# Bias rows spread by matmuls, node degrees taken from the adjacency matmul, the first weight by whole k rows, in a four-layer graph kernel on eight cores

## The edit

b1, b2 and a are loaded as single rows of one partition and spread over the 128 partitions by matmuls with a column of ones (step br, four of them), copied out of PSUM by ScalarE; ScalarE issues these loads and those of gamma and beta. The two columns of the node degrees (H w and the count of H) are appended to the right-hand operand of the matmuls of S, so that the degrees come out as two more columns of the product, and the broadcast loads of the adjacency and VectorE's products and sums over it go away. What is left of the adjacency's own load is one load late in the queue for the row sums of layer 1 (step ra). W1 is loaded and split in four pieces of 128 whole rows of k, and the y1 of tile 0 goes through k outermost, both halves of the output within each k. The matmul that spreads the beta vector has another PSUM bank and waits for t2 of tile 0. SyncE's queue no longer waits before the loads of group 1's columns and W2, with x of tiles 1 to 3 placed among the weights. The whole SCHEDULE is in a new order (its first lines are shown).

```diff
 SCHEDULE = [(step, int(index)) for step, index in (entry.split(".") for entry in """
-S.0 xb.0 xb.1 tx.0 tx.1 h.0 hd.0 w.0 w.1 txe.0 txe.1 w.2 w.3 tx.2 txe.2 h.1 y1.0 relu.0 xb.2 wc.0 st1.0 rs1.0 bv.0 bv.1 y1.1 relu.1 S.1
-gs.0 y1.2 xb.3 bv.2 bv.3 bv.4 tx.3 wa.0 st1.1 rs1.1 txe.3 w.4 w.5 t2.0 w.6 w.7 y1.3 gs.1 t2.1 t2e.0 y2.0 t2e.1 y2.1 relu.2 relu.3 st1.2
-u.0 z1.0 rs1.2 w.8 gs.2 t2.2 st1.3 rs1.3 gs.3 t2.3 u.1 rs2.0 x1.0 t2e.2 z1.1 rs2.1 t2e.3 sb.0 f.0 x1.1 y2.2 w.9 t3.0 sb.1 u.2 z1.2 y2.3
...
+br.0 xb.0 xb.1 h.0 S.0 hd.0 w.0 br.1 rs1.0 tx.0 txe.0 w.1 w.2 br.2 xb.2 w.3 relu.0 wc.0 st1.0 txe.1 y1.0 tx.1 y1.1 h.1 gs.0 w.4 tx.2 w.5
+relu.1 rs1.1 br.3 t2.0 bv.0 txe.2 st1.1 S.1 hd.1 rs1.2 t2e.0 gs.1 w.6 y1.2 tx.3 xb.3 t2.1 bv.1 txe.3 ra.0 y1.3 t2e.1 w.7 bv.2 w.8 y2.0
+relu.2 bv.3 bv.4 wa.0 st1.2 y2.1 u.0 t2.2 relu.3 gs.2 z1.0 st1.3 t2.3 rs2.0 sb.0 y2.2 t2e.2 rs1.3 x1.0 u.1 z1.1 sb.1 gs.3 t2e.3 x1.1 rs2.1
...
-    HT, An, WB, HB = (adjacent[:, k, :, :] for k in range(4))
+    HT = [adjacent[:, g, :, :] for g in range(GROUPS)]
+    HBX = adjacent[:, 2:4, :, :].rearrange("p a c j -> p (a c j)")[:, 0:CH * HX].rearrange("p (c j) -> p c j", j=HX)
+    An = F[:, :, :].rearrange("p c (g j) -> p (c g) j", g=2)
-    RSA, CNT, CNTM, BINV, DEG, DN, DMX, DRC, DIN, DINH, G1 = (per_node[:, k, :] for k in range(11))
+    RSA, CNT, CNTM, BINV, DMX, DRC, DIN, DINH, G1 = (per_node[:, k, :] for k in range(9))
+    WD = per_node[:, 9:11, :].rearrange("p a t -> p (a t)").rearrange("p (t a) -> p t a", a=2)
+    DN, DEG = WD[:, :, 0], WD[:, :, 1]
...
     S_HOME = (0, 3)
-    VEC_HOME = CH - 1
-
+    VEC_HOME = 0
+
+
+    def by_graph(bank2, h):
+        return bank2[:, h, 0:CH * HX].rearrange("p (c i) -> p c i", c=CH)
+
+    BR_HOME = (psB[1], psB[2], psA[3], psB[3])
...
     pieces = []
-    for half in range(2):
-        cols = slice(half * D, (half + 1) * D)
-        for k in (slice(0, 2), slice(2, 4)):
-            pieces.append((by_rows("L0_W1T")[:, k, cols], E4[:, k, cols], W1h[:, k, cols], W1l[:, k, cols], None))
+    for k in range(KD):
+        pieces.append((by_rows("L0_W1T")[:, k, :], E4[:, k, :], W1h[:, k, :], W1l[:, k, :], None))
...
     tx_ps, t1h, t1_sb, xb_ok, u_ok = sems("tx_ps t1h t1_sb xb_ok u_ok")
     r_psB, r_psA, b1_B, b1_A, r_sbB, r_sbA = sems("r_psB r_psA b1_B b1_A r_sbB r_sbA")
...
-        queue.dma_start(HT[:, :, :], ap["adj_T"][:, g * CH:(g + 1) * CH, :]).then_inc(adjT_in[g], 16)
-
-    def load_adjacency(queue, g):
-
-        tiles = slice(g * CH, (g + 1) * CH)
-        queue.dma_start(An[:, :, :], ap["adj"][:, tiles, :]).then_inc(adj_in[g], 16)
-        for h, half in enumerate(halfs):
-            queue.dma_start(WB[half, :, :], ap["adj"][h * C, tiles, :].partition_broadcast(C)).then_inc(adj_in[g], 16)
-
-    ADJ_LOADS = 3
+        queue.dma_start(HT[g], ap["adj_T"][:, g * CH:(g + 1) * CH, :]).then_inc(adjT_in[g], 16)
...
             load_weights(sp, i)
-            if i:
-                load_x(i)
-        sp.dma_start(vec_rows[0:KH, :], ap["L0_gamma"].rearrange("(k p) -> k p", p=P)).then_inc(vec_in, 16)
-        sp.dma_start(vec_rows[KH:2 * KH, :], ap["L0_beta"].rearrange("(k p) -> k p", p=P)).then_inc(vec_in, 16)
-        sp.wait_ge(h_ok, 1)
-        sp.wait_ge(S_ps, 1)
+        load_x(1)
         load_columns(sp, 1)
-        load_adjacency(sp, 1)
-        for dst, name in ((b1_all, "L0_b1"), (b2_all, "L0_b2")):
-            sp.dma_start(dst, ap[name].partition_broadcast(P)).then_inc(b12_in, 16)
-        for i in range(W1_PIECES, W2_PIECES):
+        load_x(2)
+        for i in range(W1_PIECES, W1_PIECES + 2):
             load_weights(sp, i)
-        sp.dma_start(wa_all[:, :], ap["L1_a"].partition_broadcast(P)).then_inc(a_in, 16)
+        load_x(3)
+        for i in range(W1_PIECES + 2, W2_PIECES):
+            load_weights(sp, i)
+        wait_rests(sp, W1_PIECES)
+        for i in range(W2_PIECES, FIRST + 2):
+            load_weights(sp, i)
+        sp.dma_start(An[:, :, :], ap["adj"][:, :, :]).then_inc(adj_in, 16)
         sp.wait_ge(AT_zero, 1)
         for h, half in enumerate(halfs):
             sp.dma_start(AT[half, :, half], ap["adj_T"][half, :, :]).then_inc(AT_in, 16)
         sp.dma_start(mrow[:, :, :, :].rearrange("p t g j -> p (t g j)"), ap["mask_rows"].partition_broadcast(P)).then_inc(masks_in, 16)
         sp.dma_start(mcol[:, :, :], ap["mask_cols"]).then_inc(masks_in, 16)
-        wait_rests(sp, W1_PIECES)
-        for i in range(W2_PIECES, FIRST + 2):
-            load_weights(sp, i)
         for i in range(FIRST + CH, PLAIN - 1):
             wait_rests(sp, W1_PIECES + i - FIRST - CH + 1)
...
             if step == "xb":
                 pool.wait_ge(tx_ps, n)
                 if t == 0:
-                    pool.wait_ge(b12_in, 2 * 16)
-                    pool.tensor_scalar(b2_all[:, :], b2_all[:, :], 0.5, None, ALU.mult).then_inc(b2_half, 1)
-                    pool.wait_ge(b2_half, 1)
+                    pool.wait_ge(rows_sb, 3)
                 pool.tensor_tensor(X[:, c, :], X[:, c, :], b2_all[:, :], ALU.add).then_inc(xb_ok, 1)
             if step == "rs1":
                 rstd(c, n, mv1, EPS).then_inc(rs1, 1)
@@ -486,7 +478,10 @@
 
     @block.scalar
     def _(act):
-        load_adjacency(act, 0)
+        for row, name, n in ((b1_all, "L0_b1", DH), (b2_all, "L0_b2", D), (wa_all, "L1_a", D)):
+            act.dma_start(row[0:1, 0:n], ap[name].rearrange("(o n) -> o n", o=1)).then_inc(rows_in, 16)
+        act.dma_start(vec_rows[0:KH, :], ap["L0_gamma"].rearrange("(k p) -> k p", p=P)).then_inc(vec_in, 16)
+        act.dma_start(vec_rows[KH:2 * KH, :], ap["L0_beta"].rearrange("(k p) -> k p", p=P)).then_inc(vec_in, 16)
 
@@ -517,6 +512,14 @@
             c, n, g = t % CH, t + 1, t // CH
             if step == "w":
                 split(t)
+            if step == "br":
+                act.wait_ge(rows_ps, n)
+                if t < 2:
+                    act.copy(b1_all[:, t * D:(t + 1) * D], BR_HOME[t]).then_inc(rows_sb, 1)
+                elif t == 2:
+                    act.mul(b2_all, BR_HOME[t], 0.5).then_inc(rows_sb, 1)
+                else:
+                    act.copy(wa_all[:, :], BR_HOME[t]).then_inc(rows_sb, 1)
             if step == "wc":
                 act.wait_ge(cols_ps, 1)
                 act.copy(vec_cols[:, :], psB[2][:, 0:2 * KH]).then_inc(cols_sb, 1)
@@ -532,7 +535,7 @@
                 if t == 0:
                     act.wait_ge(S_zero, 1)
                 for h, half in enumerate(halfs):
-                    last = act.copy(SB[half, t * CH:(t + 1) * CH, half], ps[S_HOME[t]][half, h, 0:CH * C].rearrange("p (c i) -> p c i", c=CH))
+                    last = act.copy(SB[half, t * CH:(t + 1) * CH, half], by_graph(ps[S_HOME[t]], h)[half, :, 0:C])
                 last.then_inc(S_sb, 1)
             if step == "txe":
                 act.wait_ge(tx_ps, n)
@@ -653,12 +656,13 @@
 
         def w_times_a():
 
-            dve.wait_ge(a_in, 16)
+            dve.wait_ge(rows_sb, 4)
+            dve.wait_ge(rsa_ok, 1)
             for k in range(KD):
                 dve.wait_ge(*loaded(W2_PIECES + k // 2))
                 if k:
                     dve.wait_ge(wac_ok, k)
-                dve.tensor_tensor_reduce(R[:, CH - 2, 0:D], pieces[W2_PIECES + k // 2][1][:, k % 2, :], wa_all[:, :], 1.0, 0.0, ALU.mult, ALU.add,
+                dve.tensor_tensor_reduce(F[:, :, :].rearrange("p c j -> p (c j)"), pieces[W2_PIECES + k // 2][1][:, k % 2, :], wa_all[:, :], 1.0, 0.0, ALU.mult, ALU.add,
                                          wa_col[:, k:k + 1]).then_inc(wac_ok, 1)
 
         def hyperedges(g):
@@ -666,36 +670,37 @@
             tiles = slice(g * CH, (g + 1) * CH)
             before = g * DEGREE_STEPS
             alone(adjT_in[g], 16)
-            dve.tensor_scalar(HT[:, :, :], HT[:, :, :], 0.0, None, ALU.not_equal).then_inc(degrees, 1)
-            alone(degrees, before + 1)
-            dve.reduce_sum(CNT[:, tiles], HT[:, :, :], AX.X).then_inc(degrees, 1)
+            if g:
+                dve.wait_ge(S_ps, g)
+            else:
+                dve.memset(HBX[:, :, C + 1:HX], 1.0)
+            dve.tensor_copy(HBX[:, :, C:C + 1], HT[g][:, :, 0:1]).then_inc(degrees, 1)
+            dve.wait_ge(degrees, before + 1)
+            dve.tensor_scalar(HT[g], HT[g], 0.0, None, ALU.not_equal).then_inc(degrees, 1)
             alone(degrees, before + 2)
+            dve.reduce_sum(CNT[:, tiles], HT[g], AX.X).then_inc(degrees, 1)
+            alone(degrees, before + 3)
             dve.tensor_scalar(CNTM[:, tiles], CNT[:, tiles], 1.0, None, ALU.max).then_inc(degrees, 1)
-            alone(degrees, before + 3)
+            alone(degrees, before + 4)
             dve.reciprocal(BINV[:, tiles], CNTM[:, tiles]).then_inc(degrees, 1)
-            alone(degrees, before + 4)
-            dve.tensor_tensor(HB[:, :, :], HT[:, :, :], BINV[:, tiles].unsqueeze(2).to_broadcast([P, CH, C]), ALU.mult).then_inc(hb_ok, 1)
+            alone(degrees, before + 5)
```

(93 more changed lines are left out.)

2 lines of the change are left out of this document (1 added, 1 removed).

## What the kernel has to compute

```python
# layer 0: hypergraph convolution twice, Dh = 1024
H = (adj != 0); w = adj.reshape(N, -1)[:, :C]         # w: the first row of each graph's adjacency
Dn = einsum('nce,ne->nc', H, w); Dn = where(Dn > 0, 1/Dn, 0)
Be = H.sum(axis=1);              Be = where(Be > 0, 1/Be, 0)
conv(x, W, b) = Dn * (H @ (Be * (H.T @ (x @ W.T)))) + b
h = layer_norm(relu(conv(x, W1, b1)), gamma, beta)
x = LN(2*x + conv(h, W2, b2))
# layer 1
y = x @ w; s = y @ a; A = tanh((s_i + s_j)/8)*8; A = where(A >= 0, A, 0.1*A)
A = exp(A) * adj; A = A / A.sum(-1) * adj.sum(-1)
x = LN(x + A @ x @ w)
# layer 2: three graph convolutions, relu after the first two
x = LN(x + adj @ (relu(adj @ (relu(adj @ (x @ G1) + c1) @ G2) + c2) @ G3) + c3)
# layer 3: attention with 8 heads over the nodes, adj mixed in
x = LN(x + attention(x, adj) @ Wout + bout)
```

## Where the time went without the edit

| | us |
|---|---|
| time before, median of 3 runs | 402.72 |
| lowest and highest of these | 402.61, 404.76 |
| span of the profiled execution (slowest core, core 6) | 399.0 |
| spans of the eight cores | 394.6 to 399.0 |
| TensorE busy | 359.7 (90%) |
| VectorE busy | 260.3 (65%) |
| ScalarE busy | 136.8 (34%) |
| GpSimd busy | 97.2 (24%) |

### Its profile

How to read it: one execution, slowest core, us unless ns; L and a number is a source line. 1 busy time by engine, 2 the same in 40 slices (tenths; PEclk the granted TensorE clock), 3 DMA queues, 4 the chain that set the end, 5 groups by cost and what they waited for, 6 DMA issues and landing times.

```text
span 399.0 us, 5763 instructions; the slowest of 8 cores (394.6 to 399.0 us)
## 1 busy us (share of the span) xinstructions
PE 359.7 (90%) x2175; PEld 309.8 (78%) x2175; DVE 260.3 (65%) x471; ACT 136.8 (34%) x334; POOL 97.2 (24%) x128
## 2 busy tenths in 40 slices
...
DMA packets 13675, 24.89 MB, mean 62 GB/s; under 512 B 2368, under 2 KB 3536, under 8 KB 13648
## 3 DMA queue, kind: packets, MB, share of 16 engines
...
## 4 chain that ended last, share of the span: by engine, by line
PE 63%; DVE 15%; ACT 5%; DMA 5%; SPq 4%; issue 4%; POOL 2%; ACTq 0%; POOLq 0%; DVEq 0%
PE ps L901 13%; PE ps L902 13%; PE ps L905 13%; PE ps L895 9%; PE ps L1021 4%; PE ps L1023 4%; PE ps L1022 4%; ACT E L603 3%; DMA E<-in_L_w 3%; DMA adjacent<-in_adj 2%; DVE R L709 2%; DVE sm L704 2%; SPq L267 2%; DVE Tl L620 1%; POOL sm L423 1%
## 5 line engine op out<-in xcount | busy, mean ns | idle before, releaser
L421 POOL TENSOR_SCALAR sm<-sm 128x1 f32<-128x1 f32 x40 | 14.3, 357 | 237.0 <-DVE sm L706 201.1
L620 DVE TENSOR_TENSOR Tl<-ps,Th 128x512 fp32r<-128x512 f32 x72 | 47.3, 681 | 25.9 <-ACT Th L586 13.7
L901 PE MATMUL ps<-W2h,Th 128*128 128x512 f32 x96 | 39.4, 411 | 0.6 <-DVE Tl L620 0.4
L901 PE MATMUL ps<-W1h,Th 128*128 128x512 f32 x96 | 39.5, 412 | 0.0
L902 PE MATMUL ps<-W2l,Th 128*128 128x512 f32 x96 | 39.4, 411 | 0.0
L902 PE MATMUL ps<-W1l,Th 128*128 128x512 f32 x96 | 38.4, 400 | 0.0
L905 PE MATMUL ps<-W1h,Tl 128*128 128x512 f32 x96 | 25.8, 391 | 1.2 <-DVE Tl L620 1.2
L423 POOL TENSOR_TENSOR sm<-sm,mhalf 128x1 f32<-128x1 f32 x40 | 25.9, 647 | 3.3
L568 ACT ACTIVATE R<-R 128x512 f32<-128x512 f32 x16 | 10.0, 632 | 45.3 <-DVE R L811 45.2
L709 DVE TENSOR_SCALAR R<-R,sm 128x512 f32<-128x512 f32 x24 | 20.6, 861 | 7.1 <-POOL sm L423 6.9
L603 ACT ACTIVATE E<-E,sm 128x64 f32<-128x64 f32 x64 | 21.3, 334 | 10.9 <-DVE sm L848 10.9
...
## 6 DMA issues: line engine op xcount, KB each, us to landing
...
```

The source lines that it names most:

```text
L421: pool.tensor_scalar(col(c, VE), col(c, MV + 1), eps, None, ALU.add).then_inc(ve, 1)
L620: return dve.tensor_tensor(lo, full, hi.bitcast(F32), ALU.subtract)
L901: pe.matmul(dst, hi[k], W[0][k], start=k == 0, stop=False)
```

## Forecast, written ahead of the run

TensorE was taken to bound most of the span, loads the first 46 us. Gains of 16 us (W1 product 7, hole up to 7, clock about 2), less 6 taken back, gave 402.7 - 10 = 392.7 us; predicted 393, range 388 to 399.

## Measured

The kernel now needs 3.5% less time.

| | before | after |
|---|---|---|
| time, median of 4 runs each | 403.74 us | 389.77 us |
| lowest and highest | 402.61, 405.1 | 389.36, 390.39 |
| ratio of the times, 95% interval | | 0.9653 (0.9621 to 0.9685) |
| span of the profiled execution, slowest core | 399.0 us | 388.5 us (its time 390.39 us) |
| TensorE busy, slowest core | 359.7 us | 361.3 us |

A forecast was written before the change was run, and what follows sets the result against it.

The forecast's parts named there:

- The new order as a danger only: Stages behind 60 us: new order on in-order engines might add waits worth more than the start gains, about 406 us; slower 0.07.
- The spreading matmuls in idle time: Start of the kernel: the added matmuls that spread rows fall into TensorE's idle time; no cost in the sum.
- The first W1 product ending near 16 us instead of 24.8: Start: W1 in at 11.5 us, split by 14, so the k-outermost product ends near 16 us.
- the term of 7 us: Start: gain from the earlier first W1 product, 24.8 - 16 - 2, the 2 us being tx work that comes later.
- the estimate from bytes alone: Start: adjacency columns, one x tile and W1, 2.4 MB at 263 GB/s, take 9.3 us from a start near 2 us.
- The hole of 36.6 to 46 us: TensorE idle 6.94 us there, 4.49 us of it waiting for column w a; closing it gives up to 7 us.
- the low clock behind it: Behind the hole: granted clock 0.81, first t2 takes 3.62 us at the lower level; worth about 2 us.
- VectorE taking back 6 us of the 16: Behind the hole: VectorE, busy 11.05 of 14 us, has the same work in less time, and W2 must land; costs 6 us.
- the 16 us claimed for the start: First 60 us: gains from the earlier W1 product, the hole and the low clock, before 6 us is taken back.
- W1 by whole k rows: Start: part of bringing W1 forward, with its k-outermost product ending near 16 us; no size of its own.

## Afterwards

### Why the time was right and half of its reasons were not

The forecast was 393 us, within 388 to 399, and the kernel took 389.77 us. The sum that led to it put all 10 us into the first 60 us and nothing into the rest. That division was wrong.

**The main cause of the measured 14 us is two things of about equal size.** One is the new order of layers 2 and 3: given to the old kernel alone, it took it from 404.6 to 397.13 us. There TensorE of the slowest core waited 8.6 us in named waits from 205 us on, mostly for VectorE and ScalarE in the attention, and 4.2 us after. Behind a last wait of 1.98 us the final products of the old order ran at the lower clock on seven of eight cores, 0.43 us from start to start instead of 0.23; with the new order they did so on none. The other is the first part, its loads, its degrees and its order together: the remaining 7.4 us, from 397.13 to 389.77 us. TensorE's idle time in the first 60 us of the slowest core fell from 17.7 to 9.3 us.

How the 7.4 us divide is not shown. The new code with the first part close to the old order took 404.16 us, so the code without its order brings nothing there; that run had the column w a and the fourth spreading step at places of its own, which cost it waits of 2.0 and 3.0 us. With the degrees made again from loaded rows the new kernel took 399.76 us, 10.0 us more, since VectorE then waited 12.82 us for those loads with the rests of W1 behind them; in the kernel before, where they were issued first, that wait was 4.45 us, so 10.0 us is not what the new degrees gained.

Point by point:

- **The new order as a danger only.** The prediction let the new order add waits behind 60 us, worth 406 us at the worst, and gave it no term in the sum. This is the step that failed most: the order of layers 2 and 3 alone brought 7.5 us. The profile before had the idle time to ask about: TensorE stood idle for 39.3 us of the span, about 18 of it in the first 60 us and over 20 behind them.
- **The spreading matmuls in idle time.** The prediction gave them no cost, because they would fall into idle time. They were in the chain of waits: in the new kernel TensorE waited 6.95 us for a row of 2 KB, loaded while W1 was on its way, and three spreading matmuls of 2.0 us each at the low clock stood ahead of the first product; with the fourth they are 7.3 us of work. With the rows by broadcast DMA instead, that product ended at 19.9 us and the kernel took 387.97 us, 2 us less than with them, though the intervals of the two overlap.
- **The first W1 product ending near 16 us instead of 24.8.** It ended at 24.4 us, with two tx fewer ahead of it (2 us in the sum), so the term of 7 us came out as 24.8 - 24.4 - 2, or -1.6 us. W1's loads did come early: ScalarE waited 4.5 us for them before and not at all after. But its casts stood behind its copies of the spread rows, the last rest of W1 was made at 20.3 us instead of 14, and TensorE was busy with the spreading matmuls, S and tx until 16.03 us. Even with the rows by broadcast DMA the end was 4 us later than forecast: ScalarE waited for the last piece of W1 until 14.87 us, the last rest was made at 17.2 us, and up to 17 us the matmuls ran at the low level, 0.43 us each, which the estimate from bytes alone left out. (The bytes of the estimate are 2.5 rather than 2.4 MB, 9.5 us at 263 GB/s, which leaves its landing at 11.5 us.) The reading of the profile before was off as well: its product was not held up by the last rest of W1. It began at 17.71 us, behind a tx that had waited 2.17 us for x, and reached the half that needs the last rest at 21.92 us, when that rest had been ready since 19.8.
- **The hole of 36.6 to 46 us worth up to 7 us, and the low clock behind it 2 us.** In the new kernel the hole is gone and the first t2 takes 2.05 us, not 3.62 us, as forecast. But closing the hole does not bring that by itself. With the column w a moved behind y2 of tile 1, directly ahead of the third t2, the old kernel took 404.57 us, against 404.6: TensorE's idle time from 20 to 62 us fell by 4.6 us, and from 62 to 80 us it rose by 3.35 us, with the clock at 0.91 there, because ScalarE's copies of the column now stood ahead of the third t2. The new kernel has y2 of tile 1 between the two; what that place is worth alone was not measured.
- **VectorE taking back 6 us of the 16.** That something takes back was right; its size and its engine were not. Of the 16 us claimed for the start, the median core kept 3.0 us at the end of layer 1 (176.1 to 173.1). The product that did not come earlier accounts for 8.6 of the other 13 (7 claimed, -1.6 found). No row puts the rest down to VectorE: it is busy for over 9 of each 10 us from 30 to 60 us in the new kernel, but TensorE waits three times in the first 62 us there, on every core, once for the row of a and for 1.6 and 0.8 us for ScalarE, and never for VectorE.
- **W1 by whole k rows** was counted as part of what brings W1 forward. Undone alone it cost 0.9 us (390.64 against 389.77 us), not separable from nothing.

That the range held was in part luck. The sum gave 10 us to the first part, which brought 7.4, and nothing to layers 2 and 3, which brought 7.5. These errors have opposite signs; had the first part given its 10 us, the time would have come out near 385 us, below the range. What stays open is how the 7.4 us of the first part divide between the degrees, the queue of loads and the order: they were undone one at a time, and the parts lean on each other (10.0 us for the degrees alone is more than the whole).
